# Last token tile's FFN columns in three parts with gate and up in one bank, and the other tile's up-gate products on ScalarE and GpSimd

## What was changed

**Columns of tile 1.** Its 704 hidden columns are done in three parts, 256, 256 and 192 (`LAST_PARTS`), instead of 384 and 320; gate and up of a part lie side by side in one bank (banks 0, 1, 2), where they took two. Pieces 5, 6, 7 are now these parts. So there is a `gate_up(1, 2)`, `silu_up(1, 2)`, `product(1, 2)`. `down` of tile 1 moves to bank 7.

**Products of tile 0.** ACT follows the SiLU with a second activation that copies up times `rstd` from PSUM to `hf`; POOL multiplies `hf` by `sg`. DVE no longer does them.

**Saves.** `save_weights(6)` and `(7)` copy 512 columns in one activation instead of 256 in each of two.

**Lists.** The order of calls changes on all four engines. The main moves: 

- PE: `z_rows(1)` and `turn_x(1)` earlier, `decays` later; `fc1(0, 1)` before `turn_xn(1)`, both `fc2(0, .)` before `fc1(1, 0)`; `turn_weights(1)` to `(5)` earlier, `turn_weights(7)` later, behind `gate_up(0, 1)`; `gate_up(1, 2)` behind `turn_h(4)`.
- ACT: `silu_z(1)` ahead of the exponentials; two one-element activations (Silu, then Exp) right behind `exp_segments(1)`; `turned_y(0)` before `bend_weights(0)`; `turned_xf(0)` before `save_weights(6)`; `save_weights(8)` behind `bend_piece(4)`.
- DVE: `weights(1)` behind `inputs(1)`, `weight_inverses(0)` behind `outputs(0)`, `score_weights(1)` ahead of `add_heads(0)`, `floor(1)` ahead of `centre(0)`, `product(1, 2)` between `piece_round(5)` and `piece_maxima(7)`.
- POOL: `clear_keys` from behind `weight_scales(1)` to the second place of the list; SyncE waits for it before it issues the copies of `kT`, `ctx`, `w_fc2`, `out_w`, which stand behind it in its queue. `scale_w_out` ahead of the weight quantisation. `product(0)`, `product(1)` new. `finish_weights(3)` and `(4)` behind `layer_rstd(1, 1)`.

```diff
+LAST_PARTS = ((0, 2 * P), (2 * P, 2 * P), (4 * P, FF - 4 * P))
...
-          (1, 0, *PARTS[0]), (1, 1, PARTS[1][0], 2 * P), (1, 1, PARTS[1][0] + 2 * P, PARTS[1][1] - 2 * P))
+          *((1, j, *LAST_PARTS[j]) for j in range(3)))
...
-    gate_ps = [[bank[4], bank[5]], [bank[0], bank[1]]]
-    up_ps = [[bank[3], bank[6]], [bank[2], bank[7]]]
-    dn_ps = [bank[3][:, 0:D], bank[2][:, 0:D]]
-    hT_ps = {3: bank[4], 4: bank[5], 5: bank[0], 6: bank[1], 7: bank[7]}
-    PIECE_BANKS = (0, 1, 7, 3, 6, 2, 7, 6)
+    gate_ps = [[bank[4], bank[5]], [bank[k][:, 0:2 * P] for k in range(3)]]
+    up_ps = [[bank[3], bank[6]], [bank[k][:, 2 * P:] for k in range(3)]]
+    dn_ps = [bank[3][:, 0:D], bank[7][:, 0:D]]
+    hT_ps = {3: bank[4], 4: bank[5], 5: bank[0], 6: bank[1], 7: bank[2]}
+    PIECE_BANKS = (0, 1, 7, 3, 6, 0, 1, 2)
...
+        def product(j):
+            here = part(0, j)
+            pool.wait_ge(s["sg_ready"], j + 1)
+            pool.tensor_tensor(m.hf[:, 0, here], m.hf[:, 0, here], m.sg[:, 0, here], ALU.mult).then_inc(s["h_ready"], 1)
...
         def silu_up(c, j):
...
+            last = act.activation(m.sg[:, c, here], gate_ps[c][j][:, 0:w], ACT.Silu, scale=by)
+            if c == 0:
+                last = act.activation(m.hf[:, c, here], up_ps[c][j][:, 0:w], ACT.Copy, scale=by)
+            last.then_inc(s["sg_ready"], 1)
...
         def gate_up(c, j): 
-                    pe.wait_ge(s["w_saved"], len(groups))
+                    pe.wait_ge(s["w_saved"], 6)
...
+            elif j == 2:
+                pe.wait_ge(s["w_saved"], len(groups))
```

More of the change, by code:

```diff
@@ L567, in _ @@
         masks(0)
+        clear_keys()
         masks(1)
@@ L618, in _ @@
         scale_piece(2)
+        product(0)
         finish_piece(2)
+        product(1)
         scale_piece(3)
@@ L979, in _ @@
         convolve(0)
+        z_rows(1)
         scores()
-        decays()
         segments(0)
         turn_x(0)
+        decays()
+        turn_x(1)
         segments(1)
-        z_rows(1)
         carry()
         mix(0)
-        turn_x(1)
         skip()
@@ L1043, in _ @@
         turn_h(4)
+        gate_up(1, 2)
         down(3)
+        turn_h(5)
         down(4)
-        turn_h(5)
+        down(5)
         turn_h(6)
-        down(5)
         turn_h(7)
@@ L1142, in save_weights @@
             else:
[L1143 to L1146, removed]
+                full = 2 if K_TILES[dst + 1][1] == P else 1
+                last = act.activation(m.w_dn[:, dst:dst + full, :].rearrange("p k n -> p (k n)"), w_ps[n][:, 0:full * D],
+                                      ACT.Copy, scale=SHRINK * SHRINK)
+                if full == 1:
+                    w = K_TILES[dst + 1][1]
+                    last = act.activation(m.w_dn[0:w, dst + 1, :], w_ps[n][0:w, D:2 * D], ACT.Copy, scale=SHRINK * SHRINK)
             last.then_inc(s["w_saved"], 1)
@@ L1179, in silu_up @@
             act.wait_ge(s["rstd2_ready"], c + 1)
-            act.activation(m.sg[:, c, part(j)], gate_ps[c][j][:, 0:PARTS[j][1]], ACT.Silu, scale=m.rstd[2][:, c:c + 1])\
-                .then_inc(s["sg_ready"], 1)
+            here, w, by = part(c, j), span(c, j)[1], m.rstd[2][:, c:c + 1]
+            last = act.activation(m.sg[:, c, here], gate_ps[c][j][:, 0:w], ACT.Silu, scale=by)
+            if c == 0:
+                last = act.activation(m.hf[:, c, here], up_ps[c][j][:, 0:w], ACT.Copy, scale=by)
+            last.then_inc(s["sg_ready"], 1)
         def turned_h(p):
@@ L1257, in _ @@
         last_tap(3)
+        pad(0)
         last_tap(4)
-        pad(0)
+        load_table(ACT.Silu)
+        silu_z(0)
         silu(0)
-        silu_z(0)
         silu(1)
@@ L1268, in _ @@
         exp_segments(1)
-        silu_z(1)
+        load_table(ACT.Silu)
+        load_table(ACT.Exp)
+        turned_y(0)
         bend_weights(0)
-        turned_y(0)
         gated_square(0)
@@ L1279, in _ @@
         sum_square(1)
+        bend_weights(2)
+        silu_gate(0)
         normed(1)
[L1281 to L1285, removed]
         silu_gate(1)
         bend_weights(3)
+        turned_xn(1)
         bend_weights(4)
@@ L1317, in _ @@
         silu_up(0, 1)
-        save_weights(8)
+        save_weights(7)
         turned_xf(1)
@@ L1321, in _ @@
         bend_piece(4)
+        save_weights(8)
         silu_up(1, 0)
@@ L1324, in _ @@
         turned_h(3)
+        turned_h(4)
         bend_piece(5)
-        turned_h(4)
+        silu_up(1, 2)
         bend_piece(6)
@@ L1687, in _ @@
         head_sums(0)
+        score_weights(1)
         add_heads(0)
         row_stats(2, 0)
-        score_weights(1)
+        floor(1)
         centre(0)
@@ L1693, in _ @@
         score_weights(2)
-        floor(1)
         piece_round(0)
@@ L1720, in _ @@
         piece_round(5)
-        piece_round(6)
+        product(1, 2)
         piece_maxima(7)
```

124 lines of the change are left out of this document (59 added, 65 removed).

## The computation

```python
x = x + mamba_block(layernorm(x))          # mixer, then rms norm and a gated MLP inside
x = x + mlstm(layernorm(x), ctx, ctx)      # 4 heads of 64: gates, running maximum, exp weights
x = x + ffn(layernorm(x))                  # FP4-quantised feed forward, below

def fp4_quant_dequant(x):                  # blocks of 16 along the last dim
    scale = max(max|xb| / 6, 1e-12)
    q = GRID[searchsorted(MID, |xb / scale|)] * sign(xb) * scale
def ffn(x):
    xq, hq = quantise(x), quantise(h)      # weights are quantised the same way
    h = silu(matmul(xq, wq_gate.T)) * matmul(xq, wq_up.T)      # 704 columns each
    return matmul(hq, wq_down.T)
```

## The kernel as it stood

| | |
|---|---|
| time, median of 2 runs | 112.82 us (112.72 to 112.92) |
| the profiled execution's own time | 112.71 us |
| its span, first to last instruction, slowest core (3) | 111.0 us |
| spans of the 8 cores | 110.1 to 111.0 us |
| PE busy | 103.4 us, 93% of the span |
| DVE, POOL, ACT busy | 70.4, 52.5, 48.5 us |
| granted TensorE clock, mean of the span | 0.83 of full |

### One profiled run, no edit

One profiled execution on the slowest core, in us unless ns is written; L12 is line 12 of the kernel. 1 busy time (PEld: TensorE's weight loads), 2 busy tenths in 40 slices (PEclk: granted clock), 3 DMA queues, 4 the chain that ended last, 5 costly groups with the idle time before them and its releaser, 6 DMA issues.

```text
span 111.0 us, 1684 instructions; the slowest of 8 cores (110.1 to 111.0 us)
## 1 busy us (share of the span) xinstructions
PE 103.4 (93%) x550; PEld 86.0 (77%) x550; DVE 70.4 (63%) x203; ACT 48.5 (44%) x116; POOL 52.5 (47%) x79
## 2 busy tenths in 40 slices
PE   6989999999999899999999998988997996999890
PEld 6979776448997799999899887978995564557660
DVE  6436997475976776456366745645945889568611
ACT  3158749465244445142402611635467535333300
POOL 2380980187574868999229903003433325534200
PEclk9999888888888888888888888888888888888888
DMA  1999999964990000000000000000000000000011
GB/s 31 213 296 305 293 309 328 317 261 110 183 309 31 0 9 0 3 0 0 0 0 6 0 0 0 0 0 0 0 9 0 0 0 0 0 0 0 0 47 47
DMA packets 3448, 8.62 MB, mean 78 GB/s; under 512 B 496, under 2 KB 1648, under 8 KB 3184
## 3 DMA queue, kind: packets, MB, share of 16 engines
q1 hardware_dynamic: 3152, 8.33, 25.6%
q10 hardware_dynamic: 288, 0.19, 0.6%
HBM read 8.26 MB, written 0.26 MB: 77 GB/s over the span
## 4 chain that ended last, share of the span: by engine, by line
PE 86%; ACT 5%; DMA 3%; DVE 2%; issue 1%; ACTq 0%
PE ps L780 16%; PE ps L931 11%; PE ps L633 8%; PE ps L790 8%; PE ps L948 7%; PE ps L665 4%; PE ps L754 4%; PE ps L701 4%; PE ps L737 4%; PE ps L867 3%; DMA x<-in_x 3%; PE ps L830 3%; PE ps L886 3%; PE ps L682 3%; PE ps L674 2%
## 5 line engine op out<-in xcount | busy, mean ns | idle before, releaser
L780 PE MATMUL ps<-xnT,w_fc 128*128 128x128 f32 x128 | 17.9, 308 | 0.3 <-ACT xnT L1127 0.3
L780 PEld LDWEIGHTS ps<-xnT,w_fc 128*128 128x128 f32 x128 | 17.5, 223 | 0.5 <-ACT xnT L1127 0.4
L931 PE MATMUL ps<-w_gu,xnT 128*128 128x384 f32 (+1 forms) x32 | 12.0, 538 | 0.8 <-ACT xnT L1057 0.8
L931 PEld LDWEIGHTS ps<-w_gu,xnT 128*128 128x128 f32 x32 | 6.9, 222 | 5.1 <-issue 2.7
L538 POOL TENSOR_TENSOR rstd<-mv,minus_half 128x1 f32<-128x1 f32 x6 | 3.3, 550 | 12.5 <-DVE mv L1356 12.4
L790 PE MATMUL ps<-w_fc,hid 128*128 128x256 f32 x32 | 8.8, 439 | 0.0
L505 POOL TENSOR_TENSOR wv<-ffn_w,w_inv 128x704 f32<-128x704 f32 x6 | 8.3, 1385 | 1.1 <-DVE w_inv L1552 1.1
L520 POOL TENSOR_TENSOR ffn_w<-wv,w_scale 128x704 f32<-128x704 f32 x6 | 8.3, 1386 | 0.1
L948 PE MATMUL ps<-w_in,steps 128*128 128x256 f32 (+1 forms) x24 | 7.4, 455 | 0.5 <-ACT steps L1187 0.5
L790 PEld LDWEIGHTS ps<-w_fc,hid 128*128 128x128 f32 x32 | 6.9, 223 | 1.1
L1200 ACT ACTIVATE ps<-wv 128x704 f32<-128x704 f32 x6 | 4.6, 761 | 6.2 <-DVE wv L1558 4.1
(11 more groups left out here) (219 smaller groups left out, 233.4 us busy)
## 6 DMA issues: line engine op xcount, KB each, us to landing
ffn_w<-in_ffn_w SPq DMA_DIRECT2D x6, 352.0 KB, 10.1
w_fc<-in_w_fc SPq DMA_DIRECT2D x1, 2048.0 KB, 18.3
w_fc<-in_w_fc SPq DMA_DIRECT2D x1, 1024.0 KB, 7.3
w_in<-in_w_rest SPq DMA_DIRECT2D x2, 256.0 KB, 6.0
w_out<-in_w_out SPq DMA_DIRECT2D x1, 512.0 KB, 13.3
w_in<-in_w_z SPq DMA_DIRECT2D x1, 384.0 KB, 8.1
w_in<-in_w_first SPq DMA_DIRECT2D x1, 264.0 KB, 5.0
kF<-in_ctxT SPq DMA_DIRECT2D x1, 256.0 KB, 18.2
```

The costliest lines, as they stand in the source:

```text
L780: last = pe.matmul(to[:, tile(j)], m.w_fc1[:, kk, col:col + P], m.xnT[:, kk, tile(c)], start=(kk == 0), stop=(kk == KD - 1))
L931: last = pe.matmul(to[:, 0:w], m.xT[:, c, k, :], m.w_gu[:, k, at:at + w], start=(k == 0), stop=(k == KD - 1))
```

## Measured

The edit saved 1.5% of the run time.

The changed kernel takes 110.99 us (median of 7 runs, 110.69 to 111.18), the kernel before 112.69 (6 runs, 112.56 to 112.92). The ratio is 0.985, with a 95% interval of 0.983 to 0.986: 1.7 us or 1.5% faster. That is less than the 2% that the prediction took for what a measurement can tell, but the interval lies clear of 1. The forecast was 111.1. The profiled execution took 111.14 us with a span of 109.4. In these runs, and in those of `e_front`, `e_ffn`, `e_cell` and `e_dveprod`, every core was at a granted clock of 0.83 of full; in the other experiments some or most cores stood at 1.00 in part of the executions, and only executions whose slowest core was at 0.83 are compared.

A forecast was written before the change was run, and what follows sets the result against it. PE, busy 93% of the span, was taken as the bound, with only its waits to win. 0.9 us up to `gate_up(1, 0)` plus 0.8 in the tail gave 1.7, so 111.1 us; 8 in 10 range 110.0 to 112.2.

The forecast's parts named there:

- What bounds the kernel: Whole kernel: PE is busy 93% of the span with unchanged work, so only its waits, some 4 us, can be won.
- The three stretches: `weigh(0)` end to `gate_up(0, 0)`, to `gate_up(1, 0)`, to the last product's end: predicted 9.4, 8.5 and 14.9 us.
- The list of PE's waits from 65 us on: ACT pieces between PE pieces: 67.66 to 68.05, 74.57 to 75.18, 83.87 to 84.54, 91.21 to 92.66, 104.07 to 104.57.
- Term 4: Tail: `gate_up(1, 2)` fills the wait for `turned_h(3)` and the last wait shrinks from 0.5 to 0.2; 0.8 us won.
- Term 1: Cell: `turn_weights(1)` fills the wait for `qT`, the save ahead of `arguments(1)` goes; PE is 1.5 us ahead.
- Term 2: First `gate_up`: tile 0's chain limits the lead; `gate_up(0, 0)` starts at 83.4 instead of 85.40, 2.0 us won.
- Term 3: Up to `gate_up(1, 0)`: deferred turns, a slow start and ACT's longer queue leave 0.9 of 2.0 us; start at 91.9.
- The moves costed at nothing: Earlier `z_rows(1)` and `turn_x(1)`, two table loads of 1.28 us, early `clear_keys` and later `finish_weights`: all hidden, costing nothing.
- (a): Rival at 26 to 30 us: table loads stick out, each switch stopping ACT for 2.6 us; 111.7 us, chance 0.07.
- (b): Rival: ACT's queue does not bind, so PE's remaining waits go by half; 110.1 us, chance 0.17.
- (c): Rival: the lead is lost in the cell because `floor(1)` ahead of `centre(0)` is 1 us late; 112.1 us, chance 0.1.
- (d): Rival: early copies delay `w_out`, so PE waits for it; 114.1 us if it lands at 33, chance 0.03.

The follow-up runs named there:

- e_front: Kernel before with the changed order of calls up to the first FFN product, old FFN behind; 111.41 us, ratio 0.988 to the kernel before.
- e_ffn: Kernel before with only the changed FFN half, behind the old order of calls; 112.25 us, ratio 0.996 to the kernel before.
- e_cell: Changed kernel with `turn_weights(1)`, `turn_weights(2)` and their saves back at their old places; 112.41 us, ratio 0.996 to the kernel before.
- e_dveprod: Changed kernel with tile 0's products back on DVE, without ACT's copies and POOL's products; 110.80 us, repeated as `e_dveprod2` 110.72 us.
- e_tail: Changed kernel with `gate_up(1, 2)` right behind `gate_up(1, 1)` instead of behind `turn_h(4)`; median 112.2 us.
- e_loads4: Changed kernel with the two one-element activations behind `exp_segments(1)` doubled, four table loads instead of two; median 112.2 us.
- e_keys: Changed kernel with `clear_keys` back behind `weight_scales(1)` on POOL; 111.06 us.
- e_bank7d2: Changed kernel with `turn_weights(8)` into bank 7, `turned_xf(1)` ahead of `save_weights(7)`, tile 0's products on DVE; 110.33 us, the same kernel as `e_bank7d` median 110.5.
- e_bank7: Changed kernel with `turn_weights(8)` into bank 7 instead of bank 2 and `turned_xf(1)` ahead of `save_weights(7)` on ACT; median 110.6 us.
- e_after: The changed kernel itself, run again with a second profile; 110.97 us.

## Review

### Why the prediction was right in its time, and which steps missed

**What bounds the kernel.** Right: PE's work was unchanged and only its waits moved. The three stretches came within 0.14, 0.1 and 0.1 us, each of them shorter than forecast. They win 1.9 where the forecast of them wins 1.6; that the time was met to 0.1 owes something to luck, as 0.2 went ahead of `weigh(0)`, where nothing was forecast. The list of PE's waits from 65 us on left out the one ahead of `down(3)`, though Term 4 fills it. And the ACT pieces in that list are longer than PE's waits, since PE works beside them: the three pieces to 92.66 last 1.45, and PE was idle for 0.8 of it.

**Term 1, the cell.** Right: no ACT piece ahead of `arguments(1)`, which started at 74.35 in one profile and 74.00 in the other (74.0 predicted), and the lead of 1.5 is what `e_cell` lost in its first stretch. What was wrong came between Terms 1 and 2: I had PE done by 82.3 and waiting for tile 0 until 82.55. PE was as early as that (82.24 in the second profile), but the tile was too, 0.25 ahead of the forecast, so there was no slack.

**Term 2, the first `gate_up`.** 83.61 and 83.26 for 83.4. Two parts of it were off against each other. `turn_xf(0)` took 0.50, not 0.27: I used the rate of transposes in a row, while what ACT waits for is the last result of two, 0.49 behind their start. And PE started 0.04 behind the turned tile, not 0.15. The shorter way of tile 0 was right and a little undersized. The first part of it is on DVE, as its timeline shows, which answers to the earlier trace rows:

```profile
78.18 0.20 DVE L1372 BATCH_NORM_AGGREGATE mv<-st 128x2 f32<-128x9 f32 x1
78.41 0.17 DVE L1531 SCALAR_TENSOR_TENSOR ps<-ps,sd 128x4 f32<-128x4 f32 x1
78.49 0.34 DVE L1633 TENSOR_SCALAR xf<-x,mv 128x256 f32<-128x256 f32 x1
78.86 0.43 DVE L1634 TENSOR_REDUCE ps<-xf 128x16 f32<-128x256 f32 x1
79.39 0.17 DVE L1599 SCALAR_TENSOR_TENSOR act_scale<-ps,tiny 128x16 f32<-128x16 f32 x1
```

Centring starts 0.11 behind the end of the statistics (78.38), before 0.64 behind the earlier trace rows: 0.53 won. From the end of the statistics to the end of `finish_piece(0)` the way is 4.23 for 4.93, so another 0.17 was won, where I had put 0.1 down to DVE's queue ahead of the rounding. The size was near, the cause was another: it is ACT's queue. ACT before, and then after:

```profile
80.41 0.60 ACT L1141 ACTIVATE w_gu<-ps 128x512 f32<-128x512 f32 x1 [1.20 <-PE ps L633]
...
80.96 0.40 ACT L1211 ACTIVATE ps<-weights 128x256 f32<-128x256 f32 x1
```

```profile
80.59 0.39 ACT L1226 ACTIVATE ps<-weights 128x256 f32<-128x256 f32 x1 [0.53 <-POOL weights L528]
```

Before, `bend_piece(0)` stood behind `save_weights(3)` and began 0.20 behind the end of POOL's `scale_piece(0)` (80.76); now that save is done long before, and it begins 0.03 behind (80.56). DVE's rounding began 0.03 behind it in both (81.39, 81.01). No run of its own moved the calls of DVE or this save back; their shares are read from the rows.

The chain has POOL's piece of the norm, 79.09 to 79.36, at the point where the maxima end at 79.29: a still earlier centring would give nothing, GpSimd is next, which the prediction did not name.

**Term 3, paid back.** 1.0 for the 1.1 expected. The copy's place in the chain is 0.42, as taken; it is 0.32 net, because the save behind it overlaps by another 0.1 (0.50 for the 0.60 taken). POOL's products, its own timeline:

```profile
88.22 1.00 POOL L540 TENSOR_TENSOR hf<-hf,sg 128x384 f32<-128x384 f32 x1
...
90.74 0.86 POOL L540 TENSOR_TENSOR hf<-hf,sg 128x320 f32<-128x320 f32 x1 [0.77 <-ACT hf L1197]
...
94.19 1.65 POOL L534 TENSOR_TENSOR hf<-weights,act_scale 128x384 f32<-128x384 f32 x2 [0.73 <-DVE weights L1610]
```

1.00 and 0.86 us, where 1.02 and 0.85 came from the 256-column row, and the last finish ends at 95.84 for the 95.8 predicted. They are hidden, as said; PE comes for `turn_h(4)` behind 96.22.

**Term 4, the tail.** 14.82 for 14.9. PE's waits for a turned tile of `h`, before and then after (us in total, times, longest):

```profile
PE ps L948 <- ACT steps L1187: 0.5, 2, 0.3
```

```profile
PE ps L959 <- ACT steps L1204: 0.2, 1, 0.2
```

The last wait is 0.2, as forecast, but it was 0.3 before and not 0.5, which is the length of ACT's piece; the other 0.2 is the wait ahead of `down(3)`, which went. The account of the tail left out the stronger reason for the place of `gate_up(1, 2)`, which `e_tail` brought out.

**The moves costed at nothing.** Table loads: 1.28 each, hidden, `e_loads4`. `clear_keys`: `e_keys`. `segments(1)` ended its exponentials at 26.34 for the 26.15 worked out.

**The rivals.** (a) is refuted by the rows at 26.36 and 27.86, 1.50 apart, and by `e_loads4`. (b) did not happen; `e_bank7d2` shows that its waits on ACT's queue were there to be had, by freeing a bank and not by chance. (c) did not happen: `floor(1)`, the row at 78.41, follows the statistics within 0.03 us. (d) is refuted by `e_keys`.

### What to carry to other kernels

Where one engine is busy nearly throughout, a transposition or a weight save placed right in front of a product that needs none of it costs its whole latency in this kernel; two such calls with their saves, moved past a piece of PE's own work, were worth 1.4 of 1.7 us. Ask of every engine that is relieved whether it was waited for: the product moved off DVE lengthened the one queue that PE did wait for, and a free bank was worth more (0.5 against 0.3). Judge a call that fills a gap by what is queued behind it on the other engines as well, since its place was worth 1.2 us and the wait in the gap 0.2.

### What the runs showed of the hardware

On the chip of `e_loads4`, `e_tail`, `e_bank7` and `e_bank7d` most cores ran at a granted clock of 1.00 of full, the upper of the two levels (2.4 GHz), with two or four of a die's cores at 0.83, and in a third of the executions of the kernel before all eight at 0.97 to 1.00. It then took 98.8 to 100.2 us (10 runs) instead of 112.2 to 113.7 (19). On the chip of `e_keys`, `e_after`, `e_dveprod2` and `e_bank7d2` it was 0.83 for most cores and in some executions 1.00 for two or four. In all of them the cores at 0.83 came by pairs (0 and 1, 2 and 3, and so on), and not always a whole die at once. The spans of cores side by side in one profile of `e_tail`:

```profile
core 1: 96.6 us, clock 1.000
...
core 4: 110.4 us, clock 0.832
```

0.83 of the clock is 1.14 times the time, not 1.20, which fits pieces on DVE, POOL and ACT that do not stretch: `gate_up(0, 0)` with `(0, 1)` takes 5.01 us on core 1 and 6.08 on core 4, a rounding on DVE 0.44 and 0.43. At 1.00 the gains are smaller: `e_tail` is equal to the kernel before (ratio 1.001, 0.998 to 1.004) and `e_bank7` is 0.7% faster (0.989 to 0.997), where at 0.83 they are 0.5% and 1.9% faster. In the profile of `e_bank7d`, all cores at 1.00, the chain from 64 to 75 us is mostly DVE, ACT and POOL; so there is less for moves around PE to win. What put some cores at 0.83 in one execution and not in the next wasn't tried.

A wait of PE can cost more than its length. In the profile of `e_loads4` a core at 1.00 waited 1.9 us for ACT ahead of `project_out(0)`. Engines' busy time in windows of 2 us of that core, core 1, and then of core 0, the granted clock the third number from the end:

```profile
26.00:28.00 2.00, 1.98 (x19) 1.84 (x17) 1.74 (x3) 1.97 (x5) 1.84 (x3) 1.00 1.06 302
...
30.00:32.00 2.00, 2.00 (x5) 1.64 (x6) 0.00 (x0) 1.80 (x5) 0.76 (x3) 0.50 0.18 70
```

```profile
30.00:32.00 2.00, 2.00 (x14) 1.77 (x12) 0.33 (x1) 1.60 (x5) 0.96 (x3) 1.00 0.26 101
```

On core 1 the clock falls to 0.50, the lower level (1.2 GHz), behind the wait, to be back at 1.00 by 34 us. `project_out(0)` takes 3.37 us there and 1.99 on core 3, which had the same wait (1.86) without the fall. The span of core 1 is 99.4 us, those of core 0 and core 3 are 97.8 and 98.6. Of the six cores at 1.00, all with that wait, the clock fell on two (1 and 4); what decides it is not shown. On cores at 0.83 the wait was 0.8 us long and the clock stayed where it was.
